# Weight quantisation split anew between GpSimd and VectorE, a second spin of TensorE, factor operations in two parts, and new orders of work on every engine

## What was changed

- `m_scales` makes the scales negative (the reciprocal is made positive again); `m_powers` is now two fused operations on VectorE that take the larger of magnitude and magic constant, and add the scaled weight, and then subtract it, which gives the rounded weight with its sign turned; the negative scale turns it back. GpSimd keeps the first and the last scaling and loses its addition and subtraction.
- The two GpSimd operations of `high_stage` (2048 or 2056 elements a partition) are each issued as two of half the size.
- After the first turned tokens TensorE runs 8 more spin matmuls of 512 columns on zeros, in bank 7.
- The lists of calls of TensorE, ScalarE, VectorE and GpSimd are in a new order, with new banks; from stage "x" on, sequence 1 goes first, where it was sequence 0.

The diff, cut to its core (the lists of ScalarE and VectorE follow the same new order):

```diff
             spin(12, 512, 7)
             turn_tokens("a", 0, 0, 0)
+            spin(8, 512, 7)
             a_values(0, 0)
-            turn_tokens("a", 0, 1, 1)
-            a_project(0, 2)
+            a_project(0, 1)
+            turn_tokens("a", 0, 1, 2)
+            context_values("x", x_wva, 0, 2, 3)
+            context_keys("x", x_wka, 1, 1, 1)
+            a_scores(0, 0)
+            context_values("x", x_wva, 1, 1, 3)
             a_values(1, 1)
-            a_project(1, 3)
-            context_values("x", x_wva, 1, 2, 2)
-            a_scores(1, 3)
-            a_scores(0, 0)
-            context_keys("x", x_wka, 0, 0, 1)
-            a_turn(1, 2)
-            context_values("x", x_wva, 1, 1, 3)
-            a_turn(0, 2)
-            a_weighted(1, 1)
-            context_values("x", x_wva, 0, 0, 0)
-            a_output(1, 1)
+            a_turn(0, 0)
...
+            x_project(0, "k", 4)
             fold_up(2, 2)
-            fold_up(1, 4)
-            x_project(0, "k", 2)
-            fold_up(0, 4)
-            x_scores(0, 1, 0, 0)
+            x_scores(0, 0, 0, 4)
+            x_project(1, "q", 2)
+            x_project(1, "k", 3)
+            fold_up(1, 0)
+            x_scores(1, 0, 0, 4)
+            x_scores(1, 1, 0, 0)
+            x_scores(1, 1, 1, 4)
+            x_scores(1, 0, 1, 0)
             x_scores(0, 1, 1, 4)
-            x_scores(0, 0, 1, 0)
-            x_scores(0, 0, 0, 4)
-            x_scores(1, 1, 1, 0)
-            turn_maxima("x", 0, 4)
...
-            m_product(0, 1, 0)
+            m_turn(1, 7)
+            m_product(1, 1, 6)
+            m_product(1, 0, 2)
+            m_turn(0, 6)
             m_product(0, 0, 6)
-            m_turn(1, 0)
-            m_product(1, 0, 0)
-            m_product(1, 1, 6)
-            m_turn_hidden(0, 1, 0)
-            m_turn_hidden(0, 0, 1)
-            m_down(0, 0, 1)
-            m_down(0, 1, 0)
-            m_turn_hidden(1, 0, 0)
+            m_product(0, 1, 2)
             m_turn_hidden(1, 1, 6)
+            m_turn_hidden(1, 0, 7)
             m_down(1, 0, 7)
             m_down(1, 1, 0)
+            m_turn_hidden(0, 0, 6)
...
                 v.tensor_reduce(sc, blocks(m_all[:, c * FF:(c + 1) * FF]), AX.X, ALU.max, apply_absolute_value=True).then_inc(s("m_scales"), 1)
                 v.wait_ge(s("m_scales"), 4 * c + 1)
-                v.tensor_scalar(sc, sc, 1.0 / 6.0, 1e-12, ALU.mult, ALU.max).then_inc(s("m_scales"), 1)
+                v.tensor_scalar(sc, sc, -1.0 / 6.0, -1e-12, ALU.mult, ALU.min).then_inc(s("m_scales"), 1)
                 v.wait_ge(s("m_scales"), 4 * c + 2)
                 v.reciprocal(rs, sc).then_inc(s("m_scales"), 1)
                 v.wait_ge(s("m_scales"), 4 * c + 3)
-                v.tensor_scalar(rs, rs, BELOW, None, ALU.mult).then_inc(s("m_scales"), 1)
+                v.tensor_scalar(rs, rs, -BELOW, None, ALU.mult).then_inc(s("m_scales"), 1)
 
             def m_powers(c):
 
                 v.wait_ge(s("m_abs"), c + 1)
-                v.tensor_scalar(m_magic, m_magic, ROUND, None, ALU.max).then_inc(s("m_powers"), 1)
+                v.scalar_tensor_tensor(out=m_xr, in0=m_magic, scalar=ROUND, in1=m_xr, op0=ALU.max, op1=ALU.add).then_inc(s("m_powers"), 1)
+                v.wait_ge(s("m_powers"), 2 * c + 1)
+                v.scalar_tensor_tensor(out=m_xr, in0=m_magic, scalar=ROUND, in1=m_xr, op0=ALU.max, op1=ALU.subtract).then_inc(s("m_powers"), 1)
 
             def m_tokens(b):
                 v.wait_ge(s("n_xn%d" % b), 6)
...
                         else:
                             gp.wait_ge(s("d_low"), LOW - 1)
-                    gp.tensor_tensor(new, old, bcast(weight[:, k, :, 0], 2, old.shape[2]), ALU.mult).then_inc(sem, 1)
+                    for i in (0, 4):
+                        last = gp.tensor_tensor(new[:, i:i + 4], old[:, i:i + 4], bcast(weight[:, k, i:i + 4, 0], 2, old.shape[2]), ALU.mult)
                 else:
                     gp.wait_ge(s(n + "_scaled"), done + 2)
                     gp.wait_ge(sem, done + 1)
-                    gp.tensor_tensor(new, new, other, ALU.add).then_inc(sem, 1)
+                    for i in (0, 4):
+                        last = gp.tensor_tensor(new[:, i:i + 4], new[:, i:i + 4], other[:, i:i + 4], ALU.add)
+                last.then_inc(sem, 1)
 
             def m_weights(c, part):
 
-                src, xr, magic = [w.rearrange("p (n e) -> p n e", e=BLK) for w in (m_all[:, c * FF:(c + 1) * FF], m_xr, m_magic)]
+                src, xr = [w.rearrange("p (n e) -> p n e", e=BLK) for w in (m_all[:, c * FF:(c + 1) * FF], m_xr)]
                 if part == 0:
                     gp.wait_ge(s("m_scales"), 4 * c + 4)
                     if c > 0:
@@ -1701,11 +1707,7 @@
                         gp.wait_ge(*bk.filled("x_v1"))
                     gp.tensor_tensor(xr, src, bcast(m_rs[:, c % 2, :], 2, BLK), ALU.mult).then_inc(s("m_xr"), 1)
                 else:
-                    gp.wait_ge(s("m_powers"), c + 1)
-                    gp.tensor_tensor(xr, xr, magic, ALU.add).then_inc(s("m_rounded"), 1)
-                    gp.wait_ge(s("m_rounded"), 2 * c + 1)
-                    gp.tensor_tensor(xr, xr, magic, ALU.subtract).then_inc(s("m_rounded"), 1)
-                    gp.wait_ge(s("m_rounded"), 2 * c + 2)
...
             high_stage("d", 0, 0)
             high_stage("d", 0, 1)
             high_stage("d", 1, 0)
+            high_stage("d", 1, 1)
             high_stage("f", 0, 0)
+            high_stage("d", 2, 0)
             high_stage("f", 0, 1)
+            high_stage("d", 2, 1)
             high_stage("f", 1, 0)
+            down_bias()
+            add_bias("x_xb", 1, 1, col["x_bo"], "ld_xown")
             high_stage("f", 1, 1)
             high_stage("f", 2, 0)
-            high_stage("d", 1, 1)
-            high_stage("d", 2, 0)
+            f_add_bias(1)
             high_stage("f", 2, 1)
-            high_stage("d", 2, 1)
             m_weights(0, 0)
-            f_add_bias(0)
             m_weights(0, 1)
             m_weights(1, 0)
-            f_add_bias(1)
+            f_add_bias(0)
             m_weights(1, 1)
             m_weights(2, 0)
             m_weights(2, 1)
```

More of the change, by code:

```diff
@@ L695, in tensor @@
+            a_scores(1, 1)
+            a_output(0, 3)
+            context_values("x", x_wva, 0, 1, 2)
+            a_turn(1, 3)
+            context_keys("x", x_wka, 1, 0, 1)
+            a_weighted(1, 0)
+            context_values("x", x_wva, 0, 0, 2)
+            turn_tokens("x", 1, 0, 3)
+            a_output(1, 0)
+            context_values("x", x_wva, 1, 2, 1)
+            x_values(0, 0)
             x_project(0, "q", 1)
+            context_keys("x", x_wka, 0, 0, 3)
+            turn_tokens("x", 1, 1, 2)
@@ new lines, in tensor @@
+            x_turned_scores(1, 0, 2, 4)
+            x_turned_scores(1, 0, 0, 0)
+            x_turned_scores(1, 1, 0, 2)
+            x_turned_scores(1, 0, 1, 4)
+            open_sums("x", 1, 0, 0)
+            x_turned_scores(1, 1, 1, 6)
+            x_turned_scores(1, 1, 3, 2)
+            open_sums("x", 1, 1, 1)
+            weighted("x", 1, 0, 0, 2)
+            weighted("x", 1, 0, 1, 4)
+            weighted("x", 1, 0, 2, 1)
+            weighted("x", 1, 0, 3, 0)
+            x_turned_scores(1, 1, 2, 2)
@@ new lines, in tensor @@
+            x_scores(0, 0, 1, 4)
+            weighted("x", 1, 1, 0, 3)
+            weighted("x", 1, 1, 1, 5)
+            weighted("x", 1, 1, 2, 0)
+            weighted("x", 1, 1, 3, 2)
+            context_values("c", c_wv, 1, 2, 2)
+            turn_maxima("x", 0, 1)
+            context_values("c", c_wv, 1, 0, 3)
+            turn_sums("x", 1, 4)
+            context_values("c", c_wv, 1, 1, 2)
+            context_keys("c", c_wk, 1, 1, 1)
+            context_keys("c", c_wk, 1, 0, 0)
+            x_turned_scores(0, 0, 2, 6)
@@ new lines, in tensor @@
+            x_turned_scores(0, 0, 1, 2)
+            x_turned_scores(0, 1, 1, 4)
+            x_turned_scores(0, 1, 0, 6)
+            fold_down(3, 2)
+            fold_down(1, 3)
+            x_turned_scores(0, 1, 2, 6)
+            turn_values("x", 1, 2)
+            x_turned_scores(0, 0, 0, 4)
+            x_turned_scores(0, 1, 3, 6)
+            output("x", 1, x_wo, 2)
+            open_sums("x", 0, 0, 3)
+            open_sums("x", 0, 1, 4)
+            weighted("x", 0, 0, 0, 5)
+            weighted("x", 0, 0, 1, 1)
@@ L724, in tensor @@
+            weighted("x", 0, 0, 2, 0)
+            fold_down(0, 2)
+            x_turned_scores(0, 0, 3, 6)
+            fold_down(2, 2)
+            weighted("x", 0, 0, 3, 0)
+            turn_tokens("f", 2, 1, 5)
+            weighted("x", 0, 1, 0, 3)
             weighted("x", 0, 1, 1, 2)
[L725 to L728, removed]
+            weighted("x", 0, 1, 2, 4)
+            weighted("x", 0, 1, 3, 5)
@@ L781, in tensor @@
-            turn_gate_up(0, 0, 3)
-            c_key_squares(1, 0, 4)
+            turn_sums("x", 0, 4)
+            c_key_squares(0, 1, 3)
```

(146 more changed lines are left out.)

470 lines of the change are left out of this document (160 added, 310 removed).

## The computation

```python
x = x + attn(ln(x))            # stage "a": one head of 64, causal
x = x + xattn(ln(x), ctx)      # stage "x": 16 heads of 16; softmax over own tokens and over the context, gated
x = x + butterfly_ffn(ln(x))   # stage "f": expand to 1024, 10 butterfly stages, gelu, 10 stages, contract
x = x + rope_attn(ln(x))       # stage "r": 16 heads, rotary, causal block mask
x = x + cross(ln(x), ctx)      # stage "c": 16 heads, rms norm of queries and keys
x = x + fp4_ffn(ln(x))         # stage "m": below

def fp4_quant_dequant(x):      # blocks of 16 along the last axis
    scale = max(max(abs(xb)) / 6, 1e-12)
    return GRID[searchsorted(MID, abs(xb / scale))] * sign(xb) * scale   # GRID 0 .5 1 1.5 2 3 4 6
fp4_linear = lambda x, w: fp4_quant_dequant(x) @ fp4_quant_dequant(w).T
h = silu(fp4_linear(x, w_gate)) * fp4_linear(x, w_up)                    # 256 to 704
y = fp4_linear(h, w_down)
```

## Baseline

| | before |
|---|---|
| median of 3 runs | 204.0 us (201.15 to 205.84) |
| the profiled execution | 202.16 us, span of its slowest core 200.4 us |
| spans of the 8 cores | 195.5 to 200.4 us |
| TensorE busy (weight loads) | 180.6 us, 90% (114.9) |
| VectorE, ScalarE, GpSimd busy | 116.5, 112.5, 103.8 us |
| chain that ended last | PE 73%, DVE 14%, ACT 4%, issue 4%, DMA 3% |
| longest piece of that chain on one other engine | VectorE's score maxima, 8.73 us from 38.78 |
| VectorE on that chain in the rotary stage | from 135.91 to about 143 us |
| mean granted clock by core | 0.946 to 0.991 |

### One profiled run, no edit

The page is one execution under the profiler, slowest core; times in us unless marked ns, Lnnn a source line. Parts: engine busy times, 40 slices in busy tenths (PEclk is TensorE's granted clock), DMA queues, the critical chain, the costliest instruction groups (busy, mean ns, idle before and its releaser), DMA issues.

```text
span 200.4 us, 3780 instructions; the slowest of 8 cores (195.5 to 200.4 us)
## 1 busy us (share of the span) xinstructions
PE 180.6 (90%) x1406; PEld 114.9 (57%) x1406; DVE 116.5 (58%) x230; ACT 112.5 (56%) x237; POOL 103.8 (52%) x60
## 2 busy tenths in 40 slices
PE   7699999848999999999989999998988999859594
PEld 2476676414455654669879577466454656525362
DVE  3213657299599790124375589849544155796940
ACT  3223233826988489886696964234548778622310
POOL 4011278999795699989879256570747200000000
PEclk9859999995799999999999999999999999988878
DMA  5999999910000000000000000000000000000001
GB/s 128 259 319 340 335 320 341 347 64 3 0 0 3 0 3 0 0 3 0 3 2 2 0 0 3 0 3 0 5 0 0 3 0 3 0 0 2 0 17 32
DMA packets 2546, 12.73 MB, mean 64 GB/s; under 512 B 288, under 2 KB 864, under 8 KB 1888
## 3 DMA queue, kind: packets, MB, share of 16 engines
q1 hardware_dynamic: 2384, 12.21, 19.0%
q10 hardware_dynamic: 144, 0.27, 0.4%
HBM read 12.25 MB, written 0.23 MB: 62 GB/s over the span
## 4 chain that ended last, share of the span: by engine, by line
PE 73%; DVE 14%; ACT 4%; issue 4%; DMA 3%; SPq 0%; ACTq 0%; DVEq 0%
PE PS L434 7%; PE PS L312 6%; DVE negmax L1337 5%; PE PS L303 5%; PE PS L410 5%; PE PS L595 4%; PE PS L660 4%; PE PS L509 4%; PE PS L635 3%; DMA pk_first<-first 3%; PE PS L471 2%; PE PS L386 2%; PE PS L447 2%; PE PS L548 2%; PE PS L367 2%
## 5 line engine op out<-in xcount | busy, mean ns | idle before, releaser
L935 ACT ACTIVATE PT<-PS 125x896 f32<-125x896 f32 (+1 forms) x32 | 28.9, 915 | 10.6 <-PE PS L563 4.5
L1337 DVE TENSOR_REDUCE negmax<-PS 112x4 f32<-112x448 f32 (+1 forms) x16 | 17.6, 1164 | 7.8 <-PE PS L386 7.8
L1705 POOL TENSOR_TENSOR pk_xown<-pk_xown 128x704 f32<-128x704 f32 x6 | 10.0, 1675 | 21.8 <-DVE pk_xown L1465 21.8
L434 PE MATMUL PS<-PT,V 125*32 125x112 f32 (+1 forms) x512 | 15.4, 262 | 0.1
L434 PEld LDWEIGHTS PS<-PT,V 125*32 125x32 f32 (+1 forms) x512 | 11.8, 109 | 5.6 <-issue 3.9
L410 PE MATMUL PS<-Q,K 64*125 64x448 f32 (+1 forms) x64 | 14.8, 536 | 0.0
L386 PE MATMUL PS<-K,Q 32*112 32x487 f32 x64 | 9.4, 670 | 3.9 <-DVE negmax L1337 3.8
L635 PE MATMUL PS<-pk_up,xnT 128*112 128x352 f32 x32 | 11.3, 511 | 1.2 <-ACT xnT L886 1.2
L1258 DVE TENSOR_SCALAR xn<-X,meanvar,rstd 112x256 f32<-112x256 f32 x12 | 9.2, 763 | 4.9 <-ACT rstd L882 4.9
L1266 DVE TENSOR_TENSOR X<-PS,X 112x256 f32<-112x256 f32 x8 | 3.4, 424 | 13.4 <-PE PS L462 6.8
L880 ACT ACTIVATE logvar<-meanvar,eps 112x1 f32<-112x1 f32 x12 | 3.5, 293 | 13.6 <-DVE meanvar L1252 13.5
(11 more groups left out here) (206 smaller groups left out, 438.0 us busy)
## 6 DMA issues: line engine op xcount, KB each, us to landing
pk_fp<-fp SPq DMA_DIRECT2D x1, 2112.0 KB, 34.1
pk_up<-up SPq DMA_DIRECT2D x1, 2084.0 KB, 17.8
pk_down<-down SPq DMA_DIRECT2D x1, 2072.0 KB, 24.3
pk_xown<-xown SPq DMA_DIRECT2D x1, 1282.0 KB, 11.6
pk_rope<-rope SPq DMA_DIRECT2D x1, 1024.0 KB, 29.3
pk_cross<-cross SPq DMA_DIRECT2D x1, 768.0 KB, 27.5
pk_ctx<-ctx SPq DMA_DIRECT2D x2, 375.0 KB, 8.0
pk_xaux<-xaux SPq DMA_DIRECT2D x1, 392.0 KB, 8.0
```

The lines of the kernel that those rows point to most:

```text
L434: last = pe.matmul(PS[32 * r:32 * r + 32, bank, (m * NS + i) * T:(m * NS + i + 1) * T], V[0:n, b, t, head(m, i, r), :], PT[0:n, slot, i, r ...
L935: act.activation(PT[0:n, slot], PS[0:n, bk.at(name):bk.at(name) + NS, 0:R * T], ACT.Exp).then_inc(*bk.read(name))
L1337: last = v.tensor_reduce(negmax[:, b, :, at:at + 3:2], PS[0:T, bank:bank + 4, lo:hi], AX.X, ALU.max, negate=True)
```

## A guess before measuring

TensorE was taken to bound the kernel, busy 180.6 of 200.4 us with 73% of the chain of waits. Sum: 204.0 - 1.5 (spin) - 1.5 (maxima) + 1 (rounding) - 1 (other orders) = 201.0 us, range 196.5 to 205.5.

## On the chip

Slower: a run takes 1.6% more time than it did.

The changed kernel took 205.42 us in the median of 4 runs (203.71 to 205.68), the kernel before, beside it, 202.78 us (201.15 to 205.84): ratio 1.0159, 95% interval 1.0109 to 1.0209. The profiled execution of the changed kernel took 205.68 us; its cores have spans of 199.3 to 203.9 us.

The account below looks back on a forecast made before the run.

Parts of the forecast that it names:

- the rest of the new order, -1 us: Remaining reordering of calls, with the same closing chain of quantisation for each batch: claimed to save 1 us.
- The rounding, +1 us: Weight rounding moved from GpSimd to VectorE: VectorE gains about 1.5 us a chunk, 9 in all; counted as 1 us lost.
- The forecast's slow case: VectorE's extra 9 us delay rotary-stage norms and maxima, the maxima gap keeps its low clock: 208.5 us; over 2% slower, 0.10.
- GpSimd's own gain of about 20 us: Work taken off GpSimd by moving the rounding: claimed to buy almost nothing, as GpSimd waited 21.8 us for VectorE, off the chain.
- The spin, -1.5 us: Kernel start: eight more spin matmuls cover TensorE's idle gap and keep its clock up; 2.5 us back, less about 1 late.
- The maxima, -1.5 us: Score maxima on VectorE, 40 to 50 us: starting reductions earlier, with folds and values spread among them, saves 1.5 us.

## Review

### Why the prediction was wrong

The forecast was 201.0 us, 1.5% faster than the 204.0 it set out from, by 1.5 us each for the second spin and for the earlier softmax maxima, 1 for the other orders, and 1 lost to the rounding on VectorE. The time is 205.42 us, 1.6% slower than the kernel before beside it (202.78; ratio 1.0159, interval 1.0109 to 1.0209).

**Main cause.** The new orders of work lose the time, in the rotary stage. With everything of the change but the orders, the kernel took 1.0061 times the time of before (1.0010 to 1.0112) and had the rotary stage of before to 0.1 us; with the orders it took 1.0159, and the rotary stage, from the last addition of the feed-forward stage to its own second one, took 33.1 us on a core at full clock in place of 29.7. TensorE is idle for 4.6 us of it in place of 1.9. The next stage gives 1.7 back; TensorE has turned the "down" weights ahead of it. On five of eight cores the granted clock of TensorE fell as well, to 0.66 to 0.79 in a 5 us window between 140 and 150 us, which took another 1.3 us. The slowest cores show the sum: from the feed-forward stage to the last attention's second addition 51.6 us before and 54.5 after, the closing part 29.0 and 29.8, the stages ahead of them 119.7 and 119.6; together 3.5 us, the difference of the spans (200.4 and 203.9). Moving four calls of the rotary stage (turned sums, turned values, quotients, shifts) back to where the old order has them took the ratio from 1.0159 to 1.0032 (0.9980 to 1.0084): 0.7 us of it are in the rotary stage at full clock, and only two cores had the low clock there in place of five. With two more pieces of TensorE's work moved into its waits it was 0.9994 (0.9941 to 1.0048), with no core at the low clock there.

**The step that failed: "the rest of the new order, -1 us".** It was a guess without rows, and with the -1.5 for the earlier maxima it put the orders at -2.5 us; they measured about +2 (1.0159 against 1.0061). Up to the last feed-forward addition they are 0.5 us late by themselves, and the closing part is 0.5 us longer at full clock. In the rotary stage VectorE is the full engine: it is busy 20.3 us of the 22.5 up to the first addition, with two chunks rounded there and both pairs of queries, where the old orders with the same rounding have one of each and 16.8 of 20.1. The new order puts the rounding of chunk 4, 1.8 us, between the shifts of the second sequence and the first rotary addition, with which the next stage's norm begins; in the kernel with the four calls put back the output product came earlier, and the addition still waited 1.95 us behind it. In the old order the same rounding stands behind the addition, and the stage is as long as without it. Cutting the rounding of chunks 3 and 4 to nearly nothing shortened the interval up to that addition from 22.5 to 21.2 us. That is part of it and not all: the second interval then grew by 0.7, and 2.7 of the 3.3 us remained. Which calls of VectorE and ScalarE hold them is open. It was not the late turning of the sums (in the old order it cost 0.5 us), nor free work of TensorE used up earlier: moved back into the waits, it left both intervals as they were. One crossing in the new lists was not tried alone: ScalarE makes the exponentials of the second half first and TensorE wants those of the first half first, and waits 1.3 us for them.

**The rounding, +1 us.** Moved alone it measured 1.0043 (0.9973 to 1.0113), which agrees with +1 us as well as with nothing, and left the rotary stage as it was. The working was off. Two fused operations take 1.77 us for a chunk, where 2.0 was estimated, but VectorE's busy time rose by 2.4 us and not by 9, in part because its twelve norms became 2.9 to 3.7 us shorter (of the cores compared). The forecast's slow case, that the extra work delays norms and maxima of the rotary stage, named the right stage but gave the work of the rounding as the reason; it takes the new order to put that work in the way. That GpSimd's own gain of about 20 us buys nothing was right for the old order. For the new one it was wrong: with GpSimd rounding again the new order took 1.0481, as TensorE then waits for the quantised weights themselves. Whoever judges such a change must not take its parts one by one.

**The spin, -1.5 us.** The size was right where it acts: without it the changed kernel is 1.4 us later at the last feed-forward addition. The steps were partly off. The spin takes 1.89 us and not 3, with the clock at 1.00 from 10 to 15 us where it was 0.50 (slowest cores; over all eight, one had a low clock between 5 and 25 us in place of seven, and without the spin all eight); TensorE then runs into the load of the next weights, 1.57 us, which part of the gain pays. In the whole time the difference is 0.4%, which the intervals do not separate from nothing.

**The maxima, -1.5 us.** Wrong in its worth. The last maxima of that stage are done 3.5 us earlier (64.5 us in place of 68.0, medians of the cores), and the first sequence leaves the stage 5.7 us earlier (80.9 and 86.6), yet the second leaves it at 98.5 and 98.9. Even these 0.4 us are not the order's: with the spin, the rounding and the old orders the second leaves at 97.2. TensorE is busy from 60 to 95 us without a break in both kernels (35.0 us each), so what ends early for one sequence is only work changed in order. The clock behind the gap is still low, 0.66 from 45 to 50 us.

**The closing part.** It holds the same calls, with the two sequences exchanged, and takes 26.5 us at full clock, 26.0 before. With the old orders it stayed at 26.0 with the spin and the rounding, so these 0.5 us are the orders'. Seven cores of eight had a low clock there after the change, two before. But with the old orders, the spin and the rounding it was seven too, and with the rounding alone four; each is one execution. Whether the change brings the low clock about there is open.

### What to carry to other kernels

Mark the stages by an operation that every version has, here the residual additions, and take the intervals core by core: gains ahead of a stretch in which one engine is never idle vanish there, and the loss is in the stretch with waits. When work moves onto an engine with an in-order queue, look at what stands right behind each of its pieces; 1.8 us of off-path work stood ahead of an addition that starts the next stage and held it up by 1.3; behind the addition it cost nothing. Where one engine makes two things and another uses them, look whether both lists name them in the same order. A new order tuned to shorter operations cannot be judged apart from them: here moving the rounding off GpSimd gained the old order nothing and the new one 3%.

### What the runs showed of the hardware

The norm on VectorE, 112 x 256 elements, takes 0.41 us by itself but up to 1.65 us while GpSimd runs its 704-element operations. Timelines of VectorE and GpSimd of the kernel before, core 7:

```profile
141.56 1.64 DVE L1258 TENSOR_SCALAR xn<-X,meanvar,rstd 112x256 f32<-112x256 f32 x1 [0.26 <-ACT rstd L882]
```

```profile
141.38 1.68 POOL L1705 TENSOR_TENSOR pk_xown<-pk_xown 128x704 f32<-128x704 f32 x1 [7.02 <-DVE pk_xown L1465]
```

The norm starts 0.18 us after GpSimd's operation and ends 0.14 us behind it. The three other long norms of that core (1.26, 1.36 and 1.59 us) end 0.15 us behind one. In the changed kernel two of GpSimd's four operations a chunk are gone and the twelve norms take 0.455 us in the mean on core 7 and 0.522 on core 2, in place of 0.76 on both: 2.9 to 3.7 us less in all. It is the rounding that does it: with the rounding alone moved the mean is 0.49 to 0.52 us on two cores, and in the changed kernel with the rounding back on GpSimd 0.61 to 0.65. The page "SBUF — State Buffer" of the Trainium skill, in "SBUF: two separate sides", says that the two engines share a pair of ports, and that for VectorE operations of some kinds the engine that starts first has it for its whole instruction while the other blocks. The trace agrees in that the norm does not end before GpSimd's operation; but it ends 0.14 us behind and not the 0.41 us that it takes alone, and here the measurement decides.

Windows of half a microsecond show when the clock fell in the rotary stage. On five of eight cores of the changed kernel the granted clock fell to 0.50, though all eight ran the same work with the same waits. On cores 0, 1 and 7 it fell at about 146.8 to 147.9 us, 2 us after the end of the 1.3 us in which TensorE waited for exponentials. On cores 3 and 6 it fell at about 140.4 and 139.3 us, ahead of that wait and with three shorter ones just before it (0.66, 0.27 and 0.54 us, for turned maxima, values and output). In the kernel with the four rotary calls put back, in which TensorE no longer waits for the values and the output's input, it fell on two cores, both behind the wait for exponentials; in the kernel in which that wait was 0.2 us, on none. Each is one execution, so that these waits bring it about is likely and not shown. The Trainium skill, "TensorE: Matmul & The Clock Gate" under "What's actually happening", says that the gate follows how busy the engine has recently been, and that its watching does not start anew with a kernel, so that the moment of a change differs from run to run. The trace agrees as far as one execution can tell, since on its eight cores the same waits gave a fall at one moment, at another or none.
